# A graph network on one core: the message step of TensorE turned round its gathers, a wider accumulator, deeper record reads, and half of the type one-hots kept in memory

## The chip, the cores and the metric

The kernel runs on one core of one Trainium2 chip. The metric is the device time of one execution in microseconds. The kernel before was run twice, and the median is 5825.34 us (5824.2 to 5826.49). One further execution was profiled.

## What is computed

3125 nodes with 64 features, 100,000 edges sorted by destination, 16 numbers and one of 4 types per edge. Two networks run one after the other, each followed by a residual and a layer norm:

```python
# first network, 3 message steps
for _ in range(3):
    msg = mlp(concat([h[src], h[dst], edge_attr]))        # silu between two matmuls
    agg = segment_sum(msg, dst, n) / max(deg, 1)
    h = h + mlp(concat([h, agg]))
# second network, 3 relational layers (relu behind the first two)
seg = edge_type * n + dst
agg = segment_sum(x[src], seg, 4 * n) / max(count, 1)
x = x @ root + b + einsum('rni,rio->no', agg, W)
```

## The kernel before

Edges are put into 128-edge tiles such that a tile has one block of 128 destination nodes and one span of 256 source nodes. Eight tiles are a group; there are 148 groups (`NG`), and 37 loop turns of four groups (`QUADS`), the group's place in its turn being `u`. Rows are gathered by matmul with a one-hot matrix, and summed the same way. To keep float32 accuracy a value is held as three bf16 parts of 64 columns, so a gathered row has 192 columns (`K3`).

The stages, in order of time:

- **Set-up**: edges are ranked, and 128-edge records (64 numbers and 4 of meta data) are scattered to memory by GpSimd.
- **Meta stage** (L434): SyncE reads all 148 groups of records back, 272 KB each, through four buffers; ScalarE keeps four numbers of each record (L698).
- **Three message layers** (`l` 0 to 2). Per group: TensorE gathers into the PSUM tensor `gat` (3 matmuls for each of 8 tiles, L987 to L990), transposes the destination one-hots (8, L999), loads the next group's table offsets into registers (`load_places`, L952), sums the messages of the group three back (8, L1013), and computes the next group's addresses (`rows_of`, L966 to L978). VectorE adds the three parts and the record (L1385, L1389) and, from layer 1 on, takes off the high part (L1398). ScalarE keeps the transposed one-hots (L720), computes silu twice (L728, L729), makes the middle part (L734) and copies the sums out (L741). GpSimd makes the low part (L561; in layer 0 L558 as well) and adds the sums to the accumulator `macc` (`add_sums`). In layer 0 VectorE also builds the one-hots (L1363, L1364) and the type marks (L1377), and SyncE stores the one-hots; later layers load them.
- **Three relational layers** (`l` 3 to 5). Per group: 16 gather matmuls (L987, L988) and, between them, 32 matmuls (L1026) which sum the rows of the group two back into 4 types of 128 nodes. The one-hots of destination and type, 8 of 128x512 a group in `oh4`, are built by VectorE in each layer (`type_hots`, L1405). ScalarE copies the rows (L750) and the sums (L758), VectorE joins their three parts (L1416, twice a group), GpSimd adds the result to `acc` (L623, twice a group).

Each engine runs its own program in its written order, and semaphores tie them. TensorE's program is fed by a sequencer that also runs the register instructions: `ISA` and `REGISTER_ALU` in the listings, FUSED_REGOPS, ALU_OP, TENSOR_LOAD and COMPARE_BRANCH on "PEldq" in the trace. In `stage` the addresses of the next group are worked out ahead (`pe.lower_ap`), except at the last of a turn's four groups: there the loop's first gathers work out their own, one instruction ahead of a matmul.

Of the kernel before, what the change touches and what calls it, by code (L numbers as in the profile page):

```python
# [14 lines left out]
P = 128  # L15
# [12 lines left out]
def gnn_kernel(nc, x, src, dst, edge_attr, edge_type, W1e, b1e, W2e, b2e, W1n, b1n, W2n, b2n,  # L28
# [35 lines left out]
    hots_d = nc.dram_tensor("hots_d", [NG, P, 3 * GT * P], BF16, kind="Internal").ap()  # L64
    hots_by_group = hots_d.rearrange("g p w -> p g w")
# [6 lines left out]
    with ExitStack() as ctx:  # L72
# [137 lines left out]
        mean_n, at = carve(at, NB * (HID + 1))  # L210
        mean_n = mean_n.rearrange("p (b w) -> p b w", b=NB)
        macc, at = carve(at, NB * REC)
# [19 lines left out]
        hidden, at = carve(at, NP, F32, HID)  # L232
        rows_sb, at = carve(at, TP * P, BF16)
# [86 lines left out]
        meta_loaded = [sem(f"meta_loaded{s}") for s in range(4)]  # L320
# [39 lines left out]
        hots_loaded = [sem(f"hots_loaded{s}") for s in range(4)]  # L360
        ohT_made = sem("ohT_made")
# [37 lines left out]
        def _(sp):  # L399
# [34 lines left out]
            with sp.Fori(0, QUADS) as i:  # L434
                for u in range(4):
                    sp.wait_ge(meta_kept, done(4 * i + u - 4))
                    sp.dma_start(rec_in[u].rearrange("p j w -> p (j w)"),
                                 recs_by_group[:, bass.ds(4 * i + u, 1), :].rearrange("p a w -> p (a w)")
                                 ).then_inc(meta_loaded[u], 16)
# [61 lines left out]
            sp.wait_ge(types_made, done(NG - 1))  # L501
            for l in range(1, 2 * LAYERS):
                if l == LAYERS:
                    sp.wait_ge(turned, done(LAYERS * NG - 1))
                with sp.Fori(0, QUADS) as i:
# [11 lines left out]
        def _(pool):  # L517
# [26 lines left out]
            for l in range(LAYERS):  # L544
# [19 lines left out]
                def add_sums(g, u, i, l=l):  # L564
# [4 lines left out]
                    to = [pool.snap(reg, min_val=0, max_val=REC * (NB - 1)) for reg in regs]  # L569
# [3 lines left out]
                    pool.tensor_tensor(part[:, :, 0:HID], part[:, :, 0:HID], part[:, :, HID:2 * HID], ALU.add  # L573
                                       ).then_inc(part_step, 1)
                    pool.wait_ge(part_step, 3 * n + 1)
                    pool.tensor_tensor(part[:, :, 0:HID], part[:, :, 0:HID], part[:, :, 2 * HID:K3], ALU.add
                                       ).then_inc(part_step, 1)
                    for h in range(2):
                        if l == 0:
                            if h == 1:  # L580
                                pool.wait_ge(part_step, 3 * n + 3)
                            at = macc[:, bass.ds(to[h] + HID, R)]
                            pool.tensor_tensor(at, at, part[:, h, K3:W3], ALU.add)
                        pool.wait_ge(part_step, 3 * n + 2 + h)
                        at = macc[:, bass.ds(to[h], HID)]
                        pool.tensor_tensor(at, at, part[:, h, 0:HID], ALU.add
                                           ).then_inc(part_step if h == 0 else added, 1)
# [13 lines left out]
            for k in range(LAYERS):  # L601
# [6 lines left out]
                with pool.Fori(0, QUADS) as i:  # L608
                    for u in range(4):
                        g = 4 * i + u  # L610
                        m = (LAYERS + k) * NG + g
                        steps = 3 * LAYERS * NG + k * NG + g
# [16 lines left out]
        def _(act):  # L629
# [65 lines left out]
            with act.Fori(0, QUADS) as i:  # L695
                for u in range(4):
                    act.wait_ge(meta_loaded[u], 16 * i + 16)
# [125 lines left out]
        def _(pe):  # L823
# [100 lines left out]
            for l in range(2 * LAYERS):  # L924
# [39 lines left out]
                def rows_of(u, ahead, l=l):  # L964
# [7 lines left out]
                    if ahead:  # L972
                        for pair in rows:
                            for ap in pair:
                                pe.lower_ap(ap)
# [541 lines left out]
```

## Time and profile before

| | us |
|---|---|
| median of 2 runs | 5825.34 |
| the profiled execution's own time | 5822.01 |
| its span, first to last instruction | 5820.3 |
| busy: TensorE / VectorE / ScalarE / GpSimd | 4527.6 / 4312.5 / 2918.4 / 3162.9 |

The busy times are sums over stages with different limits, so they have to be read stage by stage. The stages lie, from the span's start, at about 1326 to 1475 us (meta), 1490 to 2285, 2330 to 2966 and 3007 to 3642 us (message layers), 3690 to 4331, 4409 to 5040 and 5116 to 5747 us (relational layers).

### The profile page before, as it was taken

The page shows a single profiled execution, that of the slowest core. Times are in us where ns is not written, and L with a number is a line of the kernel's source. Part 1 is how long each engine was busy: PE and PEld are TensorE (multiplying, and loading weights), DVE is VectorE, ACT ScalarE, POOL GpSimd, SP SyncE. Part 2 cuts the span into 40 slices and gives each one's busy share as a digit, 9 for nine tenths or more (in the row PEclk, how much of TensorE's full clock was granted, in tenths as well). Part 3 has the DMA queues.
Part 4 walks back from the last instruction along what each step waited for, and adds up shares of the span by engine and source line. Part 5 has one row for each costly group of instructions (what it writes and reads, how often), then busy time and mean ns, then how long its engine had stood idle before and what let it go on. Part 6 is the DMA issues. An engine that isn't in the chain of part 4 may idle for free.

```text
span 5820.3 us, 159662 instructions
## 1 busy us (share of the span) xinstructions
PE 4527.6 (78%) x44470; PEld 3835.9 (66%) x44471; DVE 4312.5 (74%) x9971; ACT 2918.4 (50%) x4551; POOL 3162.9 (54%) x4371
## 2 busy tenths in 40 slices
PE   3666666660577776888878887899999999999998
PEld 2444444440456554777757776699988999889997
DVE  6444444440799996777757776799988999699996
ACT  1111111112455554676756766566655666466663
POOL 1777777770577775666646666233332333233332
PEclk9995555555899998999999999899998999899997
DMA  8111111117899995777747776233322333233331
GB/s 308 29 29 29 29 29 29 29 28 249 296 302 304 303 303 181 248 253 252 250 166 251 254 251 227 78 121 123 123 90 94 121 121 122 76 112 120 122 123 49
DMA packets 336337, 905.20 MB, mean 156 GB/s; under 512 B 69006, under 2 KB 81634, under 8 KB 336281
## 3 DMA queue, kind: packets, MB, share of 16 engines
q1 hardware_dynamic: 295222, 875.81, 45.4%
q0 software_dynamic: 38400, 28.13, 2.7%
q10 hardware_dynamic: 2658, 0.51, 0.0%
q8 instruction: 36, 0.59, 0.0%
q14 instruction: 21, 0.16, 0.0%
HBM read 717.13 MB, written 186.28 MB: 155 GB/s over the span
## 4 chain that ended last, share of the span: by engine, by line
DVE 25%; PE 23%; POOL 22%; issue 19%; DMA 4%; another core or an unknown queue 2%; ACT 2%; DVEq 2%; POOLq 2%; SPq 0%; ACTq 0%
POOL recs L538 14%; DVE arena L1416 12%; DVE arena L1405 11%; PE gat L987 5%; PE sums L1013 4%; PE gat L988 4%; PE gat L990 3%; POOL arena L558 3%; DMA arena<-recs 2%; PE sums L999 2%; ACT arena L734 2%; PE gat L1107 1%; DMA recs<-arena 1%; POOL arena L573 1%
## 5 line engine op out<-in xcount | busy, mean ns | idle before, releaser
L987 PE MATMUL gat<-table,arena 128*128 x7104 | 1769.8, 249 | 354.7 <-DVE arena L1389 170.5
L1026 PE MATMUL sums<-arena 128*128 128x192 bf16 x14208 | 1752.9, 247 | 54.3 <-ACT arena L758 46.4
L988 PE MATMUL gat<-table,arena 128*128 x7104 | 1766.0, 249 | 0.0
L623 POOL TENSOR_TENSOR arena<-arena 128x256 f32 x888 | 741.1, 835 | 1204.0 <-DVE arena L1416 1124.8
L1026 PEld LDWEIGHTS sums<-arena 128*128 128x128 bf16 x14208 | 1192.8, 98 | 150.3 <-ACT arena L758 142.1
L1405 DVE TENSOR_SCALAR arena<-iota_s,meta_t 128x512 bf16<-128x512 int16 x3552 | 1204.6, 398 | 0.0
L538 POOL DMA_INDIRECT recs<-arena x800 | 951.3, 1189 | 368.7 <-issue 368.7
L987 PEld LDWEIGHTS gat<-table,arena 128*128 128x128 bf16 x7104 | 696.1, 98 | 515.6 <-issue 281.6
L758 ACT COPY arena<-sums 128x768 f32<-128x768 f32 x888 | 717.5, 808 | 408.2 <-POOL arena L623 407.8
L990 PE MATMUL gat<-table,arena 128*128 x3552 | 885.0, 249 | 0.0
L1416 DVE TENSOR_TENSOR arena<-arena 128x512 f32<-128x512 f32 x888 | 835.2, 941 | 26.9 <-ACT arena L758 26.2
L750 ACT CAST arena<-gat 128x768 bf16<-128x768 f32 x888 | 711.9, 802 | 190.0 <-PE gat L988 189.7
L1389 DVE TENSOR_TENSOR arena<-arena,gat 128x256 f32<-128x256 f32 x1776 | 751.1, 423 | 61.0
L561 POOL TENSOR_TENSOR arena<-arena 128x512 bf16<-128x512 f32 x444 | 494.3, 1113 | 491.3 <-ACT arena L734 491.3
L988 PEld LDWEIGHTS gat<-table,arena 128*128 128x128 bf16 x7104 | 698.3, 98 | 33.4
L720 ACT COPY arena<-sums 128x1024 bf16<-128x1024 bf16 x444 | 447.9, 1009 | 408.4 <-PE sums L999 408.4
L1385 DVE TENSOR_TENSOR arena<-gat,arena 128x256 f32<-128x256 f32 x888 | 372.3, 419 | 305.4 <-PE gat L990 305.3
L868 PE MATMUL gat<-arena 25*125 25x39 bf16 x800 | 231.9, 290 | 408.2 <-DVE arena L1226 408.2
L683 ACT COPY arena<-gat 25x1000 bf16<-25x1000 bf16 x100 | 98.3, 983 | 834.6 <-PE gat L842 813.9
L1013 PE MATMUL sums<-arena 128*128 128x192 bf16 (+1 forms) x3552 | 374.9, 247 | 134.7 <-issue 66.9
L734 ACT CAST arena<-arena 128x512 bf16<-128x512 f32 x444 | 276.1, 622 | 326.0 <-POOL arena L558 324.3
L868 PEld LDWEIGHTS gat<-arena 25*125 25x125 bf16 x800 | 141.4, 177 | 451.4 <-DVE arena L1226 435.2
(184 smaller groups left out, 6124.8 us busy)
## 6 DMA issues: line engine op xcount, KB each, us to landing
arena<-hots_d SPq DMA_DIRECT2D x296, 768.0 KB, 4.4
arena<-hots_d SPq DMA_DIRECT2D x444, 512.0 KB, 3.5
arena<-recs SPq DMA_DIRECT2D x592, 272.0 KB, 3.6
hots_d<-arena SPq DMA_DIRECT2D x148, 768.0 KB, 6.7
arena<-rows_d SPq DMA_DIRECT2D x148, 512.0 KB, 8.7
recs<-arena SPq DMA_DIRECT2D x1, 40256.0 KB, 111.2
recs<-arena POOLq DMA_INDIRECT x800, 2.9
arena<-in_edge_attr_dram SPq DMA_DIRECT2D x100, 62.5 KB
```

Source lines behind the costliest of these rows:

```text
L538: pool.indirect_dma_start(recs, bass.IndirectOffsetOnAxis(ap=addr_out[s][:, j:j + 1].bitcast(U32), axis=0), rec_out[s][:, j, :], None).the ...
L623: pool.tensor_tensor(at, at, part[:, h, :, 0, :], ALU.add).then_inc(part_step if h == 0 else added, 1)
L750: act.copy(gb[u % 4][:, 4 * h:4 * h + 4, :], gat[:, 1024 * h:1024 * h + 1024].rearrange("p (j w) -> p j w", j=4) [:, :, 0:K3]).then_inc(ga ...
L758: act.copy(part_sum[u % 2][:, h, :, :, :].rearrange("p r m f -> p r (m f)"), accp[h].rearrange("p (r w) -> p r w", r=R)[:, :, 0:K3]).then_ ...
L987: pe.matmul(at, ohT[u][:, 0, tile], rows[j][0], start=True, stop=False)
L988: ins = pe.matmul(at, ohT[u][:, 1, tile], rows[j][1], start=False, stop=l >= LAYERS)
L990: ins = pe.matmul(at, ohT[u][:, 2, tile], dst_rows[j // HT], start=False, stop=True)
L1013: ins = pe.matmul(accp[u % 2][:, at:at + w], oh[u][:, j, :], parts[u][:, j, 0:w], start=j % HT == 0, stop=j % HT == HT - 1)
L1026: ins = pe.matmul(accp[h][:, 256 * r:256 * r + K3], oh4[u][:, t, r * P:(r + 1) * P], gb[u][:, t, :], start=t % HT == 0, stop=t % HT == HT - 1)
L1389: ins = dve.tensor_tensor(z[s][:, tiles, :], z[s][:, tiles, :], found_parts[:, tiles, m * HID:(m + 1) * HID], ALU.add)
L1405: ins = dve.tensor_scalar(oh4[u][:, j, :], iota_s[:], meta_t[:, bass.ds(GT * g + j, 1), PT - HID], None, ALU.is_equal)
L1416: dve.tensor_tensor(part[:, :, 0, :], part[:, :, 0, :], part[:, :, m, :], ALU.add).then_inc(parts_joined, 1)
```

## The change

1. **Message step.** TensorE's loop body in the message layers now begins behind the gathers of a group: register load of the next group's places, transposes, half of the next addresses, sums of three groups back, the other half, and the gathers of the next group. So the last of a turn's four steps works the next addresses out ahead as well. The first four and the last four groups are written out.
2. **Accumulator.** `macc` holds the three parts side by side (192 columns a block, 196 in layer 0 with the counts). GpSimd's `add_sums` is two adds of that width; the parts are joined once a layer, by VectorE, on the whole accumulator.
3. **Meta stage.** Eight buffers in place of four.
4. **Type one-hots.** In the first relational layer SyncE stores tiles 4 to 7 of each group's type one-hots (512 KB). In the two later layers it loads them, and VectorE builds tiles 0 to 3 alone.

```diff
-                    pool.tensor_tensor(part[:, :, 0:HID], part[:, :, 0:HID], part[:, :, HID:2 * HID], ALU.add
-                                       ).then_inc(part_step, 1)
-                    pool.wait_ge(part_step, 3 * n + 1)
-                    pool.tensor_tensor(part[:, :, 0:HID], part[:, :, 0:HID], part[:, :, 2 * HID:K3], ALU.add
-                                       ).then_inc(part_step, 1)
+                    w = W3 if l == 0 else K3
                     for h in range(2):
...
+                        if h == 1:
+                            pool.wait_ge(part_step, n + 1)
+                        at = macc[:, bass.ds(to[h], w)]
+                        pool.tensor_tensor(at, at, part[:, h, 0:w], ALU.add).then_inc(part_step if h == 0 else added, 1)
...
+            def load_types(l, g, u):
+                sp.wait_ge(summed, done(half(l, g - 4, 1)))
+                sp.dma_start(oh4[u][:, HT:GT, :].rearrange("p j w -> p (j w)"),
+                             types_by_group[:, bass.ds(g, 1), :].rearrange("p a w -> p (a w)")
+                             ).then_inc(types_loaded[u], 16)
...
+                with sp.Fori(1, QUADS) as i:
                     for u in range(4):
                         load_hots(l, 4 * i + u, u)
-                        if l < LAYERS:
-                            load_records(l, 4 * i + u, u)
+                        types(4 * i + u - late, (u + 4 - late) % 4)
...
+                def message_step(g, u, i, last=False):
+
+                    known = isinstance(g, int)
+                    if not last:
+                        load_places(g + 1, u + 1)
+                    turn_dst_hots(g, u)
+                    if not last:
+                        rows, dst_rows = offsets(u + 1)
+                        work_out(rows, dst_rows, range(HT))
+                    if not known or g >= LAG:
+                        sum_messages(g - LAG, (u + 4 - LAG) % 4)
+                    if not last:
+                        work_out(rows, dst_rows, range(HT, GT))
+                        gather_messages(g + 1, u + 1, i, rows, dst_rows)
...
                             if parts:
                                 join_parts(g - 4, u, h + 1)
-                            type_hots(g, u, h)
+                            if l == LAYERS or h == 0:
+                                type_hots(g, u, h)
...
-                    ins = dve.tensor_tensor(mean_n[:, :, 0:HID], macc_v[:, :, 0:HID],
+                    step(dve.tensor_tensor(mean, macc_v[:, :, 0:HID], macc_v[:, :, HID:2 * HID], ALU.add))
+                    step(dve.tensor_tensor(mean, mean, macc_v[:, :, 2 * HID:K3], ALU.add))
+                    ins = dve.tensor_tensor(mean, mean,
                                             deg[:, 2, :].unsqueeze(2).to_broadcast([P, NB, HID]), ALU.mult)
```

TensorE's program in message layers, at the start of a loop turn, before. L1062 ends the turn, L970 takes the offsets, L984 waits for the loaded one-hots, L987 to L990 gather; an `ISA` works out one address.

```order
L1013 MATMUL sums<-arena 128x192 x8
L1062 UNCONDITIONAL_BRANCH
L1062 ISA
L970 ISA
L984 ISA
L987 ISA
L987 MATMUL gat<-table,arena 128x192
L988 ISA
L988 MATMUL gat<-table,arena 128x192
L990 ISA
L990 MATMUL gat<-table,arena 128x192
```

The same place after the change (L1134 the loop, L1051 transposes, L1011 to L1025 offsets and addresses, L1065 sums, L1036 the wait, L1039 to L1042 gathers).

```order
L1042 MATMUL gat<-table,arena 128x192
L1134 UNCONDITIONAL_BRANCH
L1134 ISA
L998 TENSOR_LOAD places
L1049 REGISTER_ALU
L1051 MATMUL sums<-ident_b,arena 128x128 x8
L1011 ISA
L1023 ISA
L1025 ISA
L1023 ISA x2
```

The gathers with an instruction ahead of each of 16 matmuls are gone; the turn starts with the register load and the transposes.

The inner steps of a turn, TensorE, before, from the transposes of a group to the next group's first gather.

```order
L999 MATMUL sums<-ident_b,arena 128x128 x8
L952 ISA
L952 TENSOR_LOAD places
L1006 REGISTER_ALU
L1007 REGISTER_ALU
L1013 MATMUL sums<-arena 128x192 x8
L966 ISA
L975 ISA x7
L978 ISA
L984 ISA
L987 MATMUL gat<-table,arena 128x192
```

After, from the register load on.

```order
L998 TENSOR_LOAD places
L1049 REGISTER_ALU
L1051 MATMUL sums<-ident_b,arena 128x128 x8
L1011 ISA
L1023 ISA
L1025 ISA
L1023 ISA x2
L1065 MATMUL sums<-arena 128x192 x8
L1023 ISA
L1025 ISA
L1023 ISA x2
L1036 ISA
```

The register load went from behind the transposes to ahead of them, and of the nine address instructions behind the sums five stand ahead of the sums now; none is dropped.

VectorE in the two last relational layers, before, from one join (L1416) to the second next; L1405 builds a 128x512 type one-hot.

```order
L1416 TENSOR_TENSOR arena<-arena 128x8x64
L1405 ISA
L1405 TENSOR_SCALAR arena<-iota_s,meta_t 128x512
L1405 ISA
L1405 TENSOR_SCALAR arena<-iota_s,meta_t 128x512
L1405 ISA
L1405 TENSOR_SCALAR arena<-iota_s,meta_t 128x512
L1405 ISA
L1405 TENSOR_SCALAR arena<-iota_s,meta_t 128x512
L1412 ISA
L1416 TENSOR_TENSOR arena<-arena 128x8x64
L1405 ISA
```

After (L1500 the joins, L1489 the one-hots), from a group's first join to the next group's.

```order
L1500 TENSOR_TENSOR arena<-arena 128x8x64
L1489 ISA
L1489 TENSOR_SCALAR arena<-iota_s,meta_t 128x512
L1489 ISA
L1489 TENSOR_SCALAR arena<-iota_s,meta_t 128x512
L1489 ISA
L1489 TENSOR_SCALAR arena<-iota_s,meta_t 128x512
L1489 ISA
L1489 TENSOR_SCALAR arena<-iota_s,meta_t 128x512
L1498 REGISTER_ALU
L1500 TENSOR_TENSOR arena<-arena 128x8x64
L1496 ISA
```

Before, four one-hots stood behind each join; after, they stand behind the first join of a group alone, and the second is followed by the next group's first.

## Rows read from the trace of the kernel before

**Rows 1.** Busy time by stretch: meta, message layer 0, message layer 1, relational layer 4.

```profile
core 0: us, PE busy (x) PEld busy (x) DVE busy (x) ACT busy (x) POOL busy (x), PEclk, DMA share, GB/s
1326.00:1475.00 149.00, 0.15 (x1) 0.18 (x2) 0.00 (x0) 32.22 (x148) 0.24 (x1) 0.50 0.87 276
1600.00:2250.00 650.00, 460.90 (x4954) 383.67 (x4952) 629.74 (x1240) 367.15 (x620) 502.39 (x992) 0.98 0.94 303
2400.00:2900.00 500.00, 416.14 (x4747) 359.94 (x4745) 364.02 (x830) 349.46 (x591) 339.06 (x593) 1.00 0.74 252
4500.00:5000.00 500.00, 484.19 (x5572) 451.57 (x5570) 500.00 (x1162) 348.38 (x466) 194.29 (x232) 1.00 0.37 122
```

**Rows 2.** By line, windows of message layers 0, 1 and relational layer 4: first and last start.

```profile
L1364 DVE TENSOR_SCALAR arena<-arena,lane x148: 471/474/1314, 1490.7 to 2257.0; 128x1024 bf16<-128x1024 bf16 x148
L1398 DVE TENSOR_TENSOR arena<-arena x148: 684/686/805, 2334.5 to 2953.6; 128x512 f32<-128x512 f32 x148
L758 ACT COPY arena<-sums x296: 798/805/824, 4409.4 to 5040.3; 128x768 f32<-128x768 f32 x148
```

**Rows 3.** Chain of waits, message layer 1, 2600 to 2622 us (start, us, what).

```profile
2605.96 0.25 PE gat L987
...
2609.34 0.59 issue
2609.93 0.25 PE gat L987
...
2613.30 0.12 issue
2613.42 0.25 PE gat L987
...
2616.45 0.94 issue
...
2618.83 0.26 PE gat L987
```

**Rows 4.** TensorE's sequencer by line in 2609.5 to 2620 us (ns min/median/max, starts).

```profile
L984 PEldq FUSED_REGOPS  x1: 51/51/51, 2609.8 to 2609.8; - x1
...
L997 PEldq ALU_OP  x1: 32/32/32, 2610.5 to 2610.5; - x1
...
L952 PEldq FUSED_REGOPS  x1: 60/60/60, 2611.1 to 2611.1; - x1
L952 PEldq TENSOR_LOAD <-places x1: 1074/1074/1074, 2611.2 to 2611.2; - x1
...
L1062 PEldq COMPARE_BRANCH  x1: 215/215/215, 2612.6 to 2612.6; - x1
L1062 PEldq FUSED_REGOPS  x1: 180/180/180, 2612.9 to 2612.9; - x1
...
L966 PEldq FUSED_REGOPS  x1: 180/180/180, 2617.4 to 2617.4; - x1
...
L975 PEldq FUSED_REGOPS  x7: 74/74/84, 2617.7 to 2618.5; - x7
```

**Rows 5.** Timeline of GpSimd, message layer 0 (start, us, instruction, idle before).

```profile
1906.67 0.46 POOL L573 TENSOR_TENSOR arena<-arena 128x128 f32<-128x128 f32 x1
...
1908.77 1.09 POOL L558 TENSOR_TENSOR arena<-arena 128x512 f32<-128x512 f32 x1
1910.70 1.17 POOL L561 TENSOR_TENSOR arena<-arena 128x512 bf16<-128x512 f32 x1 [0.84 <-ACT arena L734]
```

**Rows 6.** Timelines of relational layers 4 and 5: TensorE, VectorE, GpSimd.

```profile
4600.07 0.49 PE L1026 MATMUL sums<-arena 128*128 128x192 bf16 x4
...
4600.57 0.49 PE L1026 MATMUL sums<-arena 128*128 128x192 bf16 x4
...
5302.04 1.60 DVE L1405 TENSOR_SCALAR arena<-iota_s,meta_t 128x512 bf16<-128x512 int16 x4
5303.56 1.22 DVE L1416 TENSOR_TENSOR arena<-arena 128x512 f32<-128x512 f32 x1
5304.69 1.13 DVE L1405 TENSOR_SCALAR arena<-iota_s,meta_t 128x512 bf16<-128x512 int16 x4
5305.75 0.67 DVE L1416 TENSOR_TENSOR arena<-arena 128x512 f32<-128x512 f32 x1
...
5302.37 0.86 POOL L623 TENSOR_TENSOR arena<-arena 128x256 f32 x1 [2.46 <-DVE arena L1416]
```

**Rows 7.** By line: SyncE's meta loads, and the mean of each message layer.

```profile
L437 SPq DMA_DIRECT2D arena<-recs x148: 332/333/359, 1324.7 to 1470.9; - x148
...
L1464 DVE TENSOR_TENSOR arena<-arena,deg x3: 1824/1824/1826, 2285.6 to 3642.1; 128x1600 f32<-128x1600 f32 x3
```

More of the change, by code:

```diff
@@ L1038, in stage @@
                         gather_ready(g, u, i)
-                    if l < LAYERS:
+                    adds = not known or g >= 2
+                    for j in range(GT):
                         if gathers:
-                            for j in range(GT):
-                                gather_tile(g, u, j, rows, dst_rows)
-                            turn_dst_hots(g, u)
+                            gather_tile(g, u, j, rows, dst_rows)
+                        if adds:
+                            sum_relation(g - 2, (u + 2) % 4, j, i)
+                        if j == 3 and gathers:
@@ L1044, in stage @@
                             load_places(g + 1, u + 1)
-                        if not known or g >= LAG:
-                            sum_messages(g - LAG, (u + 4 - LAG) % 4)
-                    else:
-                        adds = not known or g >= 2
-                        for j in range(GT):
-                            if gathers:
-                                gather_tile(g, u, j, rows, dst_rows)
-                            if adds:
-                                sum_relation(g - 2, (u + 2) % 4, j)
-                            if j == 3 and gathers:
-                                load_places(g + 1, u + 1)
@@ new lines, in _ @@
+                if l < LAYERS:
+                    load_places(0, 0)
+                    gather_messages(0, 0, 0, *rows_of(0, False))
+                    for g in range(4):
+                        message_step(g, g, 0)
+                    with pe.Fori(1, QUADS - 1) as i:
+                        for u in range(4):
+                            message_step(4 * i + u, u, i)
+                    for g in range(NG - 4, NG):
+                        message_step(g, g % 4, 0, last=g == NG - 1)
+                    for g in range(NG, NG + LAG):
+                        sum_messages(g - LAG, (g - LAG) % 4)
+                else:
+                    load_places(0, 0)
+                    at = None
+                    for g in range(4):
+                        at = stage(g, g, 0, at, last=g == 3)
+                    with pe.Fori(1, QUADS) as i:
+                        at = None
+                        for u in range(4):
+                            at = stage(4 * i + u, u, i, at, last=u == 3)
+                    for g in range(NG, NG + 2):
+                        stage(g, g % 4, QUADS)
```

147 lines of the change are left out of this document (95 added, 52 removed).

## The prediction

> **What bounds the kernel now.** I read the busy times by stretch first [rows 1], then the period of a group in each layer [rows 2], then, in the layer where no engine is busy throughout, the chain of waits and TensorE's sequencer [rows 3, 4].
>
> Each layer is 148 equal groups, so a layer costs 148 times its period. From first and last start [rows 2]: message layer 0 (2257.0 - 1490.7) / 147 = 5.21 us, layer 1 (2953.6 - 2334.5) / 147 = 4.21 us (layer 2 repeats it), relational layer 4 630.9 us over 147 groups and a bit, 4.28 us (layers 3 and 5 repeat it). The meta stage is 149 us.
>
> - *Meta*: the DMA engines are busy 0.87 [rows 1], with only waits of the four buffers between; SyncE needs 0.33 us to issue a load [rows 7], 49 us in all, and ScalarE is busy for 32 us.
> - *Layer 0*: VectorE is busy 630 of 650 us and the DMA engines 0.94 [rows 1]. GpSimd goes round in a closed chain: adds from 1906.67 to 1908.77 us, L558, 0.84 us of waiting for ScalarE, L561, and the adds again [rows 5].
> - *Layers 1 and 2*: no engine is full. In 500 us, 119 groups, VectorE is busy 3.07 us a group, ScalarE 2.94, GpSimd 2.85. The chain shows who sets the pace: TensorE, in "issue", waiting for nothing but its own sequencer: 0.59 us ahead of the gathers of an inner step, 0.94 us ahead of the sums in the first step of a turn [rows 3]. Steps run 3.97 us (from 2605.96), 3.49 (from 2609.93) and 5.41 us (from 2613.42, the first of a turn). The array itself needs less: six matmuls of 192 columns take 0.50 us back to back [rows 6], 0.083 each; 24 gathers are 2.0 us, 8 sums 0.66, 8 transposes of 128 columns by the ratio 0.44, together 3.1 us.
> - *Relational layers*: VectorE is busy 500.00 of 500 us, TensorE 484 [rows 1]. VectorE is the pace, and TensorE stands right behind it: 48 matmuls at 0.083 are 3.98 us.
>
> **The change part by part.**
>
> *Message step, layers 1 and 2.* The number of address instructions stays; what changes is what they stand behind. Clock the new inner step from its first gather. In the trace the gathers start at 2609.93, the sequencer has handed on all 24 at 2610.5 (L997) and 8 transposes at 2611.1 (L952) [rows 4]. So it runs ahead: at 2610.5 about 7 of 24 gathers have gone through the array. After the change the register load comes right there, at +0.57 us: 0.12 to get to it, 1.07 itself, 0.15 for what follows, so it ends at +1.9, under the gathers, which end at +2.0. Transposes run to +2.45. Five address instructions follow: the first takes 0.24 (L966 at 2617.4, next at 2617.7), the others 0.133 (seven starts from 2617.7 to 2618.5) [rows 4], 0.77 with 0.15 for the waits: sums start at +2.85, 0.4 late. The other four and a wait are 0.63, nearly all under the sums (0.66): next gather at +3.5. The first step of a turn has the branch too, 0.215 and 0.18 us [rows 4] and hand-overs, 0.6 together, and nothing covers it: 4.05. A turn is 3 x 3.5 + 4.05 = 14.55 us where it was 4 x 4.21 = 16.85; 2.3 us x 37 turns x 2 layers = **-170 us**. Late next is VectorE at 3.07 us busy with its hand-overs, some 3.2, so it does not take the gain back by its own work. Bounds: the array's and VectorE's 3.2 us (-300), and no gain within inner steps (rival 2, -33).
>
> [...]
>
> *Layer 0.* TensorE isn't the pace there, so the step gives nothing. GpSimd's adds shrink: 2.10 us from 1906.67 to 1908.77 now [rows 5]; two adds of 196 columns then, each between 0.46 us (128 columns [rows 5]) and 0.86 (256 [rows 6]), so 1.3 to 1.7 and the chain 4.4 to 4.8 us. What is late next are the DMA engines: 5.21 x 0.94 = 4.90 us with no gap at all. I take 5.04, halfway, since a queue is hardly ever without gaps: 0.17 x 148 = **-25 us** (0 to -46, and -90 if the engines have more to give than their busy share says).
>
> *Accumulator, layers 1 and 2.* GpSimd isn't late (2.85 of 4.21 us), so shorter adds give nothing. The joining moved to VectorE: two passes more over 128x1600 numbers in each message layer, on the path between the last add and TensorE's transposes, 1.82 us each as the pass there now [rows 7]: 6 x 1.82 = **+11 us**. The larger clear of `macc` lies under the node update.
>
> *Meta.* 149 x 0.87 = 130 us is the floor by the busy share; I take 133, **-16 us** (0 to -19).
>
> *Type one-hots.* In layers 4 and 5 four of eight L1405 go. They are the four that cost 1.60 us, as one of them stands still while GpSimd's L623 of 0.86 us runs; the other four cost 1.13 [rows 6]. VectorE falls to some 1.13 + 1.22 + 0.67, with hand-overs about 3.2 us. TensorE becomes the pace at 3.98, and I add 0.07 for the first step of a turn, whose gathers still carry their addresses: 4.05. (4.28 - 4.05) x 296 = **-68 us** (-30 to -89). The loads double the traffic: 122 GB/s x 4.28 us is 0.52 MB a group; 1.04 MB in 4.05 us are 258 GB/s, where layers 1 and 0 moved 252 and 303 [rows 1]. SyncE gets a wait for `summed` of the group four back, with the next load of gather one-hots queued behind it; that wait ends in the same step as the one for `gathered` ahead of it, so nobody is held. Layer 3 stores as much and stays VectorE's: 0 (to +5 for its wait on the stores, four groups old).
>
> *Sum*, against the profiled execution's 5822.0: -16 - 25 - 170 + 11 - 68 = -268, 5554; the median of the runs is 3.3 us above the profiled one: **5557 us**, 4.6% less. Two per cent, 117 us, is about what a measurement of this kernel tells from no change.
>
> **Rivals.**
>
> 1. *GpSimd holds up VectorE in layers 1 and 2.* An L1416 of 128x512 that starts inside an L623 takes 1.22 us, and 0.67 otherwise [rows 6]. L1398 has the same form, and now meets only short adds (684 to 805 ns [rows 2]); the new adds last some 0.66 us. Held by one in each group, VectorE's 3.2 us become 3.85, a turn 15.4: the gain falls from 170 to 107, **5620 us**. Against it: L1398 may fall between adds as it does now. [...]
> 2. *Moved, not shortened.* If the sequencer's total is the bound, inner steps stay at 3.97 us and only the first step's surplus goes: 3 x 3.97 + 4.5 = 16.4, a gain of 33 us, **5694 us**. For it: no instruction was dropped from an inner step. Against: the sequencer reached L997 early and then stood behind a full queue, time that the load would fill.
> 3. *Layer 0 follows GpSimd's chain* to 4.6 us: -90 for -25, **5492 us**. Against: 0.94 busy.
> 4. *Slower: the register load is not covered.* If the sequencer got to it only when the gathers are through, the step is 2.0 + 1.34 + 0.92 + 0.63 = 4.9 us, a turn 4 x 4.9 + 0.6 = 20.2: +248 where I have -170, **5975 us**. It decides when the lead falls below about 0.7 us; the rows show 1.4 (17 pairs at 0.083).
> [...]
>
> **How the numbers follow.** Forecast 0.64, rival 1 0.12, rival 2 0.10, rival 3 0.07, rival 4 0.04, rival 5 0.03. The range of 5465 to 5655 takes in the forecast with its bounds, and rivals 1 and 3, and leaves out 0.17. Faster by over 2%: all but rival 4 and half of rival 2, which lies at the limit of 5709: 0.91; within 2% 0.05; slower 0.04.
>
> **What would show it.** In layers 1 and 2 starts of L1398's successor 3.6 us apart, "issue" ahead of the sums of some 0.4 us and almost none ahead of the gathers. In layer 0 a period near 5.0 with DMA share above 0.95. In layers 4 and 5 VectorE at about 0.8, and TensorE's matmuls without gaps. In the meta stage a share near 1. The forecast is wrong if the TENSOR_LOAD starts later than 0.7 us behind the first gather, if L1398 takes over 1 us, or if TensorE waits for type one-hots.

## The result and the profile after

The changed kernel takes 5584.76 us (median of 2 runs, 5573.7 to 5595.81), 0.9587 of the time before (95% interval 0.9505 to 0.9669): 240.6 us less, where 268 were forecast. The profiled execution is the one of 5573.7 us, with a span of 5572.0, 248.3 us under that of before.

Busy time by stretch, answering [rows 1]: meta, message layer 0, message layer 1, relational layer 4.

```profile
core 0: us, PE busy (x) PEld busy (x) DVE busy (x) ACT busy (x) POOL busy (x), PEclk, DMA share, GB/s
1325.00:1400.00 75.00, 0.00 (x0) 0.00 (x0) 0.00 (x0) 21.92 (x101) 0.00 (x0) 0.50 1.04 382
1550.00:2200.00 650.00, 481.95 (x5049) 394.16 (x5050) 629.22 (x1261) 388.13 (x631) 467.20 (x508) 0.97 0.94 308
2350.00:2800.00 450.00, 393.53 (x4701) 353.78 (x4701) 358.92 (x823) 347.22 (x587) 304.92 (x353) 1.00 0.82 278
4300.00:4800.00 500.00, 500.00 (x5966) 487.14 (x5964) 346.08 (x748) 375.30 (x498) 208.66 (x249) 1.00 0.72 261
```

By line, first and last start, answering [rows 2] (layer 0, layer 1, layer 4).

```profile
L1448 DVE TENSOR_SCALAR arena<-arena,lane x148: 473/818/1460, 1448.9 to 2204.0; 128x1024 bf16<-128x1024 bf16 x148
L1482 DVE TENSOR_TENSOR arena<-arena x148: 682/684/918, 2278.4 to 2839.3; 128x512 f32<-128x512 f32 x148
L802 ACT COPY arena<-sums x296: 798/805/807, 4240.1 to 4830.8; 128x768 f32<-128x768 f32 x148
```

Read against [rows 2], as the prediction read them:

| | before | after | saved | forecast |
|---|---|---|---|---|
| start of layer 0 | 1490.7 | 1448.9 | 42 | 16 |
| layer 0, us a group | 5.21 | (2204.0 - 1448.9) / 147 = 5.14 | 11 | 25 |
| layer 1 (2 repeats it) | 4.21 | (2839.3 - 2278.4) / 147 = 3.82 | 58 each, 117 | 170 |
| layer 4 (5 repeats it) | 4.28 | 590.7 / 147.5 = 4.00 | 40 each, 80 | 68 |
| two joins a layer | | +3.6 each | -11 | -11 |

The sum is 239 of the 248 us; layer 3 did not move. Two terms came out larger than forecast and the two of the message layers smaller, so the total lies nearer to the forecast than its parts do. That is luck, not working: the largest term alone missed by 53 us.

The chain of waits in layer 1, answering [rows 3] (start, us, what), shows that the message step still waits for TensorE's sequencer, now ahead of the transposes (L1051) as well as of the sums (L1065).

```profile
2564.30 0.64 issue
2564.93 0.62 PE sums L1051 x8
2565.55 0.37 issue
2565.92 0.82 PE sums L1065 x8
...
2570.60 0.08 PE gat L1042
2571.18 0.09 PE gat L1039
2572.18 0.24 issue
2572.42 0.62 PE sums L1051 x8
2573.04 0.28 issue
```

The register load (L998) in three steps of that turn, answering [rows 4]; the steps' first gathers start at 2562.14, 2566.58 and 2570.01. The first of them is the first of the loop turn.

```profile
L998 PEldq TENSOR_LOAD <-places x1: 1076/1076/1076, 2563.7 to 2563.7; - x1
...
L998 PEldq FUSED_REGOPS  x1: 60/60/60, 2567.1 to 2567.1; - x1
L998 PEldq TENSOR_LOAD <-places x1: 1077/1077/1077, 2567.2 to 2567.2; - x1
...
L998 PEldq FUSED_REGOPS  x1: 60/60/60, 2571.1 to 2571.1; - x1
L998 PEldq TENSOR_LOAD <-places x1: 1074/1074/1074, 2571.2 to 2571.2; - x1
```

VectorE beside it: L1473 ends the reading of half a group out of `gat`; these are the second halves.

```profile
2562.17 0.88 DVE L1473 TENSOR_TENSOR arena<-arena,gat 128x256 f32<-128x256 f32 x2
...
2565.65 0.87 DVE L1473 TENSOR_TENSOR arena<-arena,gat 128x256 f32<-128x256 f32 x2
...
2570.08 0.88 DVE L1473 TENSOR_TENSOR arena<-arena,gat 128x256 f32<-128x256 f32 x2
```

In the step that begins at 2566.58 the load comes 0.6 us behind the first gather, as forecast: VectorE had ended the reading just before (2566.52). In the next it comes at +1.2, just behind 2570.96, where VectorE is through with the second half of the group before, and TensorE's own gathers into that half start again (2571.18). The step after that has it at +0.7. In the first step of the turn it comes at +1.6: the sequencer's next instruction after the gathers starts at 2563.16, 0.1 us behind the end of VectorE's reading (2563.05), and the loop's branch takes another 0.54 us. The lengths of the four steps follow: 4.44 us where the load comes at +1.6 (forecast 4.05), 3.43 and 3.53 where it comes at +0.6 and +0.7 (forecast 3.5), and 3.96 where it comes at +1.2 (forecast 3.5).

GpSimd in layer 0, answering [rows 5] (start, us, instruction, idle before):

```profile
1904.25 1.17 POOL L610 TENSOR_TENSOR arena<-arena 128x512 bf16<-128x512 f32 x1 [0.84 <-ACT arena L778]
1906.23 0.72 POOL L627 TENSOR_TENSOR arena<-arena 128x196 f32 x1 [0.81 <-issue]
1907.13 0.59 POOL L627 TENSOR_TENSOR arena<-arena 128x196 f32 x1 [0.19 <-POOL arena L627]
1907.72 1.17 POOL L607 TENSOR_TENSOR arena<-arena 128x512 f32<-128x512 f32 x1
```

The adds are shorter, 1.49 us from 1906.23 to 1907.72 where they were 2.10, but 0.81 us of waiting for no semaphore stands ahead of them, while VectorE builds its one-hots.

VectorE in layer 4, answering [rows 6]: one row of four one-hots a group, with waits between.

```profile
4504.32 1.26 DVE L1500 TENSOR_TENSOR arena<-arena 128x512 f32<-128x512 f32 x1 [1.17 <-ACT arena L802]
4505.51 1.13 DVE L1489 TENSOR_SCALAR arena<-iota_s,meta_t 128x512 bf16<-128x512 int16 x4
4506.56 0.68 DVE L1500 TENSOR_TENSOR arena<-arena 128x512 f32<-128x512 f32 x1
```

### The profile page after: what moved, and what is told of

The parts are those of the page before. It is cut to its first block, busy times and chain, and to the rows that moved or that the text cites. A ratio compares the mean times of both kernels' runs of the same rounds, so it can differ in the third digit from the quotient of the medians.

```text
span 5572.0 us, 155284 instructions
## 1 busy us (share of the span) xinstructions
PE 4466.4 (80%) x44470; PEld 3849.3 (69%) x44471; DVE 3856.5 (69%) x8795; ACT 2936.1 (53%) x4551; POOL 3019.0 (54%) x3187
## 4 chain that ended last, share of the span: by engine, by line
PE 44%; DVE 20%; POOL 15%; issue 13%; DMA 4%; another core or an unknown queue 2%; DVEq 1%; ACT 0%; POOLq 0%; SPq 0%; ACTq 0%
POOL recs L587 15%; PE sums L1086 14%; PE gat L1039 8%; PE gat L1040 7%; DVE arena L1500 4%; PE sums L1065 4%; DVE arena L1489 4%; PE gat L1042 4%; PE sums L1051 3%; DVE arena L1473 3%; DVE arena L1447 2%; DVE arena L1469 2%; DMA arena<-recs 2%; DVE arena L1448 2%
## 5 line engine op out<-in xcount | busy, mean ns | idle before, releaser
L1039 PE MATMUL gat<-table,arena 128*128 x7104 | 1772.6, 250 | 106.7 <-DVE arena L1473 60.4
L663 POOL TENSOR_TENSOR arena<-arena 128x256 f32 x888 | 727.4, 819 | 1140.3 <-DVE arena L1500 1061.1
L1086 PEld LDWEIGHTS sums<-arena 128*128 128x128 bf16 x14208 | 1206.1, 98 | 70.2 <-ACT arena L802 48.1
L1500 DVE TENSOR_TENSOR arena<-arena 128x512 f32<-128x512 f32 x888 | 764.1, 860 | 401.5 <-ACT arena L802 401.0
L1042 PE MATMUL gat<-table,arena 128*128 x3552 | 889.7, 250 | 0.0
L1039 PEld LDWEIGHTS gat<-table,arena 128*128 128x128 bf16 x7104 | 701.3, 99 | 207.4 <-DVE arena L1473 108.0
L610 POOL TENSOR_TENSOR arena<-arena 128x512 bf16<-128x512 f32 x444 | 525.9, 1184 | 542.0 <-ACT arena L778 542.0
L1473 DVE TENSOR_TENSOR arena<-arena,gat 128x256 f32<-128x256 f32 x1776 | 746.8, 421 | 60.9
L1489 DVE TENSOR_SCALAR arena<-iota_s,meta_t 128x512 bf16<-128x512 int16 x2368 | 780.5, 389 | 0.0
L627 POOL TENSOR_TENSOR arena<-arena 128x192 f32 (+1 forms) x888 | 626.4, 705 | 132.9 <-POOL arena L627 83.3
L1469 DVE TENSOR_TENSOR arena<-gat,arena 128x256 f32<-128x256 f32 x888 | 370.6, 417 | 196.4 <-PE gat L1042 196.1
L1065 PE MATMUL sums<-arena 128*128 128x192 bf16 (+1 forms) x3552 | 369.9, 247 | 139.7 <-issue 106.9
```

The source lines that it names most:

```text
L627: pool.tensor_tensor(at, at, part[:, h, 0:w], ALU.add).then_inc(part_step if h == 0 else added, 1)
L663: pool.tensor_tensor(at, at, part[:, h, :, 0, :], ALU.add).then_inc(part_step if h == 0 else added, 1)
L1039: pe.matmul(at, ohT[u][:, 0, tile], rows[j][0], start=True, stop=False)
L1042: ins = pe.matmul(at, ohT[u][:, 2, tile], dst_rows[j // HT], start=False, stop=True)
L1086: ins = pe.matmul(accp[h][:, 256 * r:256 * r + K3], oh4[u][:, t, r * P:(r + 1) * P], gb[u][:, t, :], start=t % HT == 0, stop=t % HT == HT - 1)
L1473: ins = dve.tensor_tensor(z[s][:, tiles, :], z[s][:, tiles, :], found_parts[:, tiles, m * HID:(m + 1) * HID], ALU.add)
```

## The experiments

All are changes to the changed kernel, and "more" or "less" is against its 5584.76 us. Its two runs lie 22 us apart, so single differences of ten or twenty microseconds rest on the periods read from the traces and not on these totals.

### One part undone at a time

**The message step as before**, all else as after (`message_step` left out, the old order put back):

```diff
+                        gather_ready(g, u, i)
+                        for j in range(GT):
+                            gather_tile(g, u, j, rows, dst_rows)
+                        turn_dst_hots(g, u)
+                        load_places(g + 1, u + 1)
...
+                    sum_messages(g - LAG, (u + 4 - LAG) % 4)
+                    return rows_of(u + 1, True) if gathers and not last else None
```

> The changed kernel with TensorE's message step as before, all other parts kept. Theory (the step is worth what layers 1 and 2 gained): their period goes back from 3.82 to 4.2 us, 117 us, about 5700, layer 0 unmoved. Rival (the accumulator has a share in the gain, through shorter work of GpSimd): the period is 4.0 to 4.1, 5640 to 5670.

Measured: 5720.87 us (5718.93 to 5722.82), 0.981 of before [0.9788, 0.9831], 136 us more. Layers 1 and 2 take 4.23 us a group again, as the theory had it and not the rival; layer 0, which was to stay, takes 5.27. The step is worth 0.41 x 296 = 122 us in layers 1 and 2, with the other parts in place.

**GpSimd joins the parts per group again**, on top of VectorE's two passes:

```diff
+                    pool.tensor_tensor(part[:, :, 0:HID], part[:, :, 0:HID], part[:, :, HID:2 * HID], ALU.add
+                                       ).then_inc(part_step, 1)
...
-                        pool.tensor_tensor(at, at, part[:, h, 0:w], ALU.add).then_inc(part_step if h == 0 else added, 1)
+                        pool.tensor_tensor(at, at, part[:, h, 0:HID], ALU.add
+                                           ).then_inc(part_step if h == 0 else added, 1)
```

> The changed kernel with GpSimd's short adds as before (parts joined in each group), the accumulator's layout and VectorE's two joins a layer kept. Theory (in layers 1 and 2 GpSimd is not in the loop that sets the step): 3.82 us stay there; layer 0 goes back from 5.14 to 5.2, 10 us, about 5595. Rival 1 of the prediction (the longer adds hold VectorE): the step falls to 3.65 and the time to about 5545.

Measured: 5638.83 us (5634.63 to 5643.03), ratio 0.9669 [0.9646, 0.9692], 54 us more. Layers 1 and 2 take 3.87 us for 3.82, layer 0 5.36. Neither the theory (3.82, 5595 us) nor the rival (3.65, 5545 us) came out: the short adds help everywhere, also where GpSimd was not late.

**Four record reads in flight**:

```diff
-                sp.wait_ge(meta_kept, done(g - 8))
+                sp.wait_ge(meta_kept, done(g - 4))
```

> The changed kernel with four record reads in flight in the meta stage instead of eight, and nothing else. Theory: the 40 us that the stretch up to message layer 0 lost (16 were forecast from a busy share of 0.87) all come from the reads in flight, so the share was no ceiling: about 5625 us, with the stage at 276 GB/s again. Rival: 16 to 19 us from the reads and the rest from elsewhere in the set-up: about 5603 us.

Measured: 5626.01 us (5623.82 to 5628.21), ratio 0.9641 [0.9555, 0.9727], 41 us more. In its trace layer 0 starts at 1493.2 us, for 1448.9 with eight and 1490.7 before, so the reads in flight are the whole gain of the stretch. The stage, in the window of 1325 to 1400 us:

```profile
1325.00:1400.00 75.00, 0.00 (x0) 0.00 (x0) 0.00 (x0) 15.23 (x70) 0.00 (x0) 0.50 0.86 269
```

The same 16 engines move 269 GB/s at a share of 0.86 and 382 at 1.04, so the share of 0.86 was no ceiling of the rate.

**No stored type one-hots**: VectorE builds all eight in each relational layer.

```diff
-                            if l == LAYERS or h == 0:
+                            if True:
                                 type_hots(g, u, h)
```

> The changed kernel without the stored type one-hots: VectorE builds all eight of a group in all three relational layers, nothing is stored or loaded for them. Theory: layers 4 and 5 go back from 4.01 to 4.28 us a group and layer 3 does not move, 2 x 148 x 0.27 = 80 us more: about 5665 us. Rival: TensorE's other order or GpSimd gave part of it, or the store costs layer 3 some of what it gives later: under 60 us more, below 5645 us.

Measured: 5664.23 us (5662.24 to 5666.21), ratio 0.9707 [0.962, 0.9793], 79.5 us more. All three relational layers take 4.28 us, as the theory had it; the stores cost layer 3 nothing.

### What holds the register load

**The load ahead of the second half's gathers.** It moves among the group's own gathers, ahead of the wait for VectorE (`gat_read`) that the second half has:

```diff
                         gather_tile(g, u % 4, j, rows, dst_rows)
+                        if j == 3:
+                            load_places(g + 1, u + 1)
...
-                    if not last:
-                        load_places(g + 1, u + 1)
```

> The changed kernel, with the register load of the next group's places moved in the message layers from behind all gathers of a group to between its two halves, ahead of the wait for VectorE's reading. Theory (the sequencer cannot pass that wait, so the load starts at the later of 0.55 us behind the first gather and VectorE's second read): the load now starts 0.1 to 0.2 us behind the first gather in every step, the second half of the gathers stands some 0.4 us, but the step falls from 3.82 to about 3.6 us in layers 1 and 2, 63 us in all: about 5520. Rival (GpSimd's longer adds hold VectorE, and so the step): the step stays at 3.8 and the time at 5585.

**The same, one tile later** (`j == 4`), which puts that wait and three matmuls ahead of the load.

> The same load one tile further on: behind the first gather matmuls that carry the wait for VectorE's reading. Theory (the wait holds the sequencer): in the steps in which VectorE is late the load still starts about 1 us behind the first gather, and layers 1 and 2 stay at 3.7 to 3.8 us a group, 5555 to 5585. Rival (only the queue's room holds the sequencer, a waiting matmul does not): the load starts within 0.3 us of the first gather in every step, and as only 9 matmuls stand behind it, the step falls to 3.4, 5465.

Measured: 5473.99 us (5468.72 to 5481.36), ratio 0.9383 [0.9367, 0.94], for `j == 3`; 5622.67 (5617.72 to 5627.62), ratio 0.9641 [0.9618, 0.9664], for `j == 4`. One tile is three matmuls, 0.25 us of the array; it changes the kernel by 149 us, 0.49 us a group in layers 1 and 2: they take 3.47 us with `j == 3` and 3.96 with `j == 4`, which is worse than the 3.82 of the changed kernel. Both expectations had the mechanism, and both missed the size (3.6, and 3.7 to 3.8). The trace of `j == 4`, two steps of layer 1: the sequencer's load and the VectorE instruction that ends the reading.

```profile
2501.39 0.88 DVE L1473 TENSOR_TENSOR arena<-arena,gat 128x256 f32<-128x256 f32 x2
...
2505.58 0.87 DVE L1473 TENSOR_TENSOR arena<-arena,gat 128x256 f32<-128x256 f32 x2
```

```profile
L998 PEldq FUSED_REGOPS  x1: 60/60/60, 2502.3 to 2502.3; - x1
...
L998 PEldq FUSED_REGOPS  x1: 60/60/60, 2506.5 to 2506.5; - x1
```

VectorE ends at 2502.27 and 2506.45; the register work starts at 2502.3 and 2506.5, and so in the next step (2510.21, 2510.3). It is the same in all 114 steps between 2350 and 2800 us: the register work starts 0.05 to 0.06 us behind the end of VectorE's reading, while its distance to the step's first gather goes from 0.23 to 1.12 us. So the load follows VectorE's reading, and not the number of gathers that the array has taken: the sequencer does not get past three matmuls of which the first has a wait that is not met. In the changed kernel, where the load stands behind all the gathers, the register work of 58 of the 88 inner steps in that window begins 0.10 to 0.13 us behind that reading; in the other 30, where it ended earlier, 0.52 to 0.53 us behind the first gather. With `j == 3` the load starts 0.2 us before or behind the step's first gather, and layer 1 looks different:

```profile
2350.00:2750.00 400.00, 376.96 (x4614) 348.96 (x4612) 372.29 (x808) 347.43 (x579) 292.82 (x347) 1.00 0.91 307
```

```profile
L1473 DVE TENSOR_TENSOR arena<-arena,gat 128x256 f32<-128x256 f32 x462 | 194.3, 421 | 15.9
L1482 DVE TENSOR_TENSOR arena<-arena 128x512 f32<-128x512 f32 x115 | 99.7, 867 | 0.2
L1469 DVE TENSOR_TENSOR arena<-gat,arena 128x256 f32<-128x256 f32 x231 | 96.0, 416 | 11.7 <-PE gat L1042 8.0
```

(By line, VectorE, that window: busy us, mean ns | idle before.) No "issue" is left among TensorE's waits between 2400 and 2700 us, only waits for VectorE. A group takes 3.47 us, of which VectorE is busy (194.3 + 99.7 + 96.0) / 115.5 = 3.38. By these waits VectorE is now the pace; no run took work from it to test that. L1482 takes 867 ns on average where its median was 684: the sign of rival 1, once the slack is gone.

### What sets layer 0

**The subtraction L607 on VectorE**, as in layers 1 and 2:

```diff
-                    if l == 0:
-                        pool.wait_ge(msg_ready, done(n))
...
-                        pool.tensor_tensor(left[s], msg[s], parts[u][:, :, 0:HID], ALU.subtract).then_inc(left_made, 1)
...
-                        if l > 0 and h == 1 and (not isinstance(g, int) or g > 0):
+                        if h == 1 and (not isinstance(g, int) or g > 0):
```

> The changed kernel, with one pass of message layer 0, the subtraction that takes the high part off the message (L607, 128x512 numbers, 1.2 us a group), moved from GpSimd to VectorE, which does it in layers 1 and 2 already (682 ns there). Theory: in layer 0 (5.14 us a group, where I had forecast 5.04) VectorE and GpSimd shut each other out, so VectorE's 0.97 busy is partly standing still inside its own instructions while GpSimd's run; take 1.2 us of GpSimd's work away and pay 0.7 us on VectorE, and the period falls to some 4.6 to 4.8 us, 148 x 0.34 to 0.54 = 50 to 80 us less: about 5520 us. Rival: VectorE is full with its own work; then a pass more makes 5.14 + 0.68 = 5.82 us, 100 us more: about 5685 us. A second rival, the DMA engines set the period (busy share 0.94): no change, 5585 us.

Measured: 5658.3 us (5653.77 to 5658.69), ratio 0.9697 [0.963, 0.9763], 73 us more; 5.71 us a group. The theory (5520 us) fell, and the time lies nearer to the first rival (5685): 1.2 us off GpSimd gave VectorE next to nothing, and the added pass cost it nearly in full.

**GpSimd's adds between its two subtractions** (layer 0 alone, those of one group further back):

```diff
                         pool.tensor_tensor(left[s], msg[s], parts[u][:, :, 0:HID], ALU.subtract).then_inc(left_made, 1)
+                    if between is not None:
+                        between()
                     pool.wait_ge(mid_made, done(n))
...
+                            low_part(4 * i + u - 1, (u + 3) % 4,
+                                     lambda u=u, i=i: add_sums(4 * i + u - 5, (u + 3) % 4, i))
```

> The changed kernel; in message layer 0 alone GpSimd's two adds to the accumulator stand between its subtractions L607 and L610 (those of the group five back instead of four), where it now waits 0.84 us for ScalarE's middle part; no work is added or dropped. Taking L607 off GpSimd had cost 73 us instead of gaining: VectorE paid the pass in full. So my theory now is that the two engines go round together: GpSimd's circle (L607 1.17, wait 0.84, L610 1.17, held 0.8 to 1.0 by VectorE's one-hots, two adds with 0.19 between them 1.4, in sum 5.1 to 5.5 us) sets the pace, and VectorE's own work is some 4.3 us with its hand-overs. With the wait filled the circle is 4.3 to 4.7 us: 148 x 0.4 to 0.6 = 60 to 90 us less, about 5510 us. Rival 1: VectorE's own instructions and those that GpSimd takes from it stay the same in sum wherever the adds stand, and VectorE is the pace: within 15 us of 5585. Rival 2: the DMA engines end it at 5.14 x 0.94 = 4.83 us: 46 us less, about 5540 us with a DMA share near 1.

Measured: 5538.61 us (5536.23 to 5540.39), ratio 0.9514 [0.9498, 0.953], 46 us less; 4.87 us a group. The theory (5510 us) and rival 1 (within 15 us of 5585) missed. It is the size of rival 2, but not its reason: the DMA share stayed at 0.95 while the rate rose from 308 to 325 GB/s, and in the next run it reached 341 at 0.98.

**The adds of layer 0 cut to 4 columns**:

```diff
-                    w = W3 if l == 0 else K3
+                    w = 4 if l == 0 else K3
```

> The changed kernel with GpSimd's adds of message layer 0 cut to 4 columns of 196, which leaves out nearly all of that layer's sums and counts. In six kernels layer 0's period has been 3.8 us and what VectorE's four instructions between SBUF operands (three one-hots, the type marks) took above their least durations, 1.1 to 1.6 us. Theory: the period is this sum, and the second part is GpSimd's time that falls on them; with 1.1 us less of 3.7 us of GpSimd's work it falls from 1.34 to 0.8 or 1.0 us, the period to 4.6 to 4.8 us and stays 3.8 + the held time to within 0.05: 50 to 80 us less, about 5520 us. Rival: the DMA engines or TensorE set the period, and VectorE's long instructions are what its spare time looks like; then the period stays at 5.1 us whatever the held time is: 5585 us.

Measured: 5497.87 us (5497.5 to 5498.23), ratio 0.9433 [0.9414, 0.9451], 87 us less; 4.67 us a group. This kernel leaves out 192 of 196 columns of layer 0's sums, so its output is not that of the networks, and the time is no gain to be had; the instructions that follow are the same.

VectorE by line in layer 0 (busy us, mean ns | idle before), after, with the short adds, and with L607 on VectorE: the three one-hots of a group (L1447 twice, L1448; in the last kernel L1442, L1443) and the type marks (L1461, L1456).

```profile
L1473 DVE TENSOR_TENSOR arena<-arena,gat 128x256 f32<-128x256 f32 x504 | 212.0, 421 | 17.3
L1447 DVE TENSOR_SCALAR arena<-arena,lane 128x1024 bf16<-128x1024 bf16 x252 | 184.2, 771 | 3.5 <-issue 0.2
...
L1448 DVE TENSOR_SCALAR arena<-arena,lane 128x1024 bf16<-128x1024 bf16 x126 | 97.7, 775 | 0.0
L1461 DVE TENSOR_TENSOR arena<-iota_r,arena 128x32 bf16<-128x32 f32 x127 | 79.7, 627 | 0.0
```

```profile
L1473 DVE TENSOR_TENSOR arena<-arena,gat 128x256 f32<-128x256 f32 x429 | 180.5, 421 | 14.7
L1447 DVE TENSOR_SCALAR arena<-arena,lane 128x1024 bf16<-128x1024 bf16 x214 | 164.9, 811 | 2.9
...
L1448 DVE TENSOR_SCALAR arena<-arena,lane 128x1024 bf16<-128x1024 bf16 x107 | 62.8, 587 | 0.0
L1461 DVE TENSOR_TENSOR arena<-iota_r,arena 128x32 bf16<-128x32 f32 x107 | 25.9, 242 | 0.0
```

```profile
L1442 DVE TENSOR_SCALAR arena<-arena,lane 128x1024 bf16<-128x1024 bf16 x208 | 175.4, 882 | 6.2 <-issue 6.2
...
L1443 DVE TENSOR_SCALAR arena<-arena,lane 128x1024 bf16<-128x1024 bf16 x104 | 86.3, 830 | 0.0
...
L1456 DVE TENSOR_TENSOR arena<-iota_r,arena 128x32 bf16<-128x32 f32 x105 | 32.2, 307 | 0.0
```

The least durations of these are 473 and 176 ns. What they take above that, 2 x (L1447 - 473) + (L1448 - 473) + (L1461 - 176), is taken as the time that VectorE stands still inside them ("held"), here in us a group as means over groups 10 to 140 of each kernel:

| kernel | period | held | period - held |
|---|---|---|---|
| before | 5.25 | 1.43 | 3.82 |
| after | 5.14 | 1.33 | 3.81 |
| message step as before | 5.27 | 1.46 | 3.81 |
| joins per group | 5.40 | 1.59 | 3.81 |
| L607 on VectorE | 5.75 | 1.31 | 4.44, with the added pass of 0.6 |
| adds between | 4.90 | 1.09 | 3.81 |
| adds of 4 columns | 4.67 | 0.86 | 3.81 |

In all of them layer 0 is 3.8 us of VectorE and what is held. By itself that is little more than bookkeeping, as VectorE is busy 0.96 to 0.97 of the layer in each kernel. What tells is that the period moved with the held time when only GpSimd's work was moved or cut; the rival, that the long instructions are only what spare time looks like, would have kept the period. A round of GpSimd's own is not the pace either: with L607 on VectorE GpSimd is busy 0.43 of the time, for 0.72, and the period is longer. And between 1600 and 2100 us every one of these instructions that took over 0.1 us more than its least overlapped an instruction of GpSimd: 191 before, 207 after, 137 with the adds between, 107 with adds of 4 columns. The four and two instructions a group that read PSUM (L1473, L1469) take about 421 and 414 ns in each kernel, whatever GpSimd does. That is why moving L607 gave nothing: 0.91 of its 1.20 us ran beside those. In the changed kernel, from 1500 to 2200 us, the 416 of 544 L1473 that overlapped an instruction of GpSimd took 420 to 424 ns, and the other 128 took 420 to 422. The 225 of 272 L1447 that overlapped one took from 473 to 1478 ns, 836 on average, and the other 47 took 473 to 487. Why the one-hots are held and those that read `gat` are not, no run shows.

### Both together

**The early load and the adds between**, the two edits above in one kernel:

> Both in one: the register load of the message step among the gathers, ahead of the second half of them, and GpSimd's adds of layer 0 between its two subtractions. If the two gains are of different layers they add up: 5474 - 75 = about 5400 us by the theory of the last run, 5474 by its rival 1, 5428 by its rival 2.

Measured: 5451.81 us (5445.52 to 5459.48), ratio 0.9363 [0.9348, 0.9379]. Layers 1 and 2 are at 3.47 us, but layer 0 at 5.06 for 4.87, so the sum of the two gains (5428 us) was not reached.

**The early load in layers 1 and 2 alone**:

```diff
+                        if l > 0 and j == 3:
+                            load_places(g + 1, u + 1)
...
-                    if not last:
+                    if l == 0 and not last:
                         load_places(g + 1, u + 1)
```

> As the last run, but the register load stands among the gathers in message layers 1 and 2 alone; in layer 0 it stays where the change put it, since there the early load took 5.19 us a group where the change took 5.14, and with the moved adds 5.07 where the moved adds alone took 4.90. Theory: the gains are of different layers and add up, 5538.6 - 2 x 148 x (3.815 - 3.463) = about 5435 us. Rival: layer 0's period follows from the meeting of VectorE and GpSimd and differs from kernel to kernel by chance; then 5452 us, as before.

Measured: 5433.97 us (5425.77 to 5434.74), ratio 0.9319 [0.9306, 0.9332], as the sum of the parts had it; layer 0 4.90, layers 1 and 2 3.47. This is the fastest kernel, 2.7% under the changed one. With the early load in layer 0 as well, its period less the held time is 5.07 - 1.18 = 3.89 us; what adds the 0.08 there was not followed up.

## Why the prediction was right or wrong

The direction, the range and the places of the gain were right, but the step that carries the largest term was not: the step of TensorE's program was worth 117 to 122 us in layers 1 and 2, and the stored one-hots 80. Four terms of the sum were off.

- **Message step: the term was mis-sized, -117 for -170.** The step that failed is "after the change the register load comes right there, at +0.57 us". It came at +0.6 and +0.7 us in two steps of the turn shown, which took the forecast 3.5 us, and at +1.2 and +1.6 in the others, where the sequencer was held by the second half's unmet wait on VectorE. So what followed, transposes, five addresses, sums, came later too: these two steps took 3.96 and 4.44 us, nearly what rival 2 gave to all of them, and the loop gathers, VectorE, load, addresses, gathers ran at 3.82 us for 3.64. The prediction's own sign of being wrong, a TENSOR_LOAD later than 0.7 us behind the first gather, is there in both. It had seen VectorE only as an engine with work of its own, and left out that TensorE's wait for VectorE also stops the register work behind it. The trace of before had a hint: in the step of [rows 4] VectorE's reading ended at 2610.35, 0.1 us ahead of L997 (VectorE's row stands below this list). The prediction read the late handing on of the 8 transposes there as a full queue. The experiment with `j == 3` against `j == 4` decides for a held sequencer where the load of the changed kernel is late; why the transposes of before were handed on late, when that wait had been met, and how deep the queue is, stays open. Late next was to be VectorE at "some 3.2": with the load out of the way its busy time is 3.38, of which L1482's longer mean is 0.18, and the step 3.47.
- **Meta: -42 for -16.** The step that failed is "149 x 0.87 = 130 us is the floor by the busy share". Eight reads in flight moved 382 GB/s, where the share of 0.87 had moved 276 [rows 1].
- **Layer 0: -11 for -25, in this execution.** Two kernels with the same code in layer 0 (the ones with four reads and without stored one-hots) took 5.23 and 5.24 us, no less than the 5.21 of before; the two runs of the changed kernel lie 22 us apart, twice this term. So the gain there is not clear of nothing. Its 5.04 us stood halfway because "a queue is hardly ever without gaps", the author's estimate, which no row shows. "What is late next are the DMA engines" failed: it is VectorE, busy 629 of 650 us before and after, of whose 5.14 us a group 1.33 are held; the DMA engines had more to give (325 GB/s with the adds between, for 308), and the sign of a share above 0.95 did not come. The shorter adds let GpSimd meet other instructions of VectorE (L1448 775 ns for 474 [rows 2], L1461 627 ns where L1377, the same before, took 1071), not fewer. "The step gives nothing" there is not safe either: with the new step and the joins per group layer 0 took 5.36 us, more than before. That may be the step or the other parts; no run has the step alone.
- **Type one-hots: -80 for -68.** TensorE became the pace, as forecast: 500.00 of 500 us, three steps of a turn at 3.96 us, which is 48 matmuls, and the fourth, with the first gathers' addresses, takes some 0.25 us more, 0.06 a group for 0.07. VectorE fell to 0.69 of the time (forecast about 0.8), and DMA moved 261 GB/s (forecast 258).
- **Accumulator, layers 1 and 2: +11 held for the joins**, 1.82 us each as below; "shorter adds give nothing" did not: 0.05 us a group, 16 us in two layers, by the experiment that puts the joins back.

```profile
L1553 DVE TENSOR_TENSOR arena<-arena x3: 1824/1824/1824, 2228.8 to 3472.2; 128x1600 f32<-128x1600 f32 x3
```

VectorE's reading in the step of [rows 4], kernel before:

```profile
2609.47 0.88 DVE L1389 TENSOR_TENSOR arena<-arena,gat 128x256 f32<-128x256 f32 x2
```

Of the rivals, 2 and 4 are refuted by the period, 3.82 us where they had 4.1 and 5.05; what two of the four steps have in common with rival 2 is said above. The 17 pairs of rival 4 are the gathers that, by the prediction's estimate, the array had still to do at 2610.5 us, each with its weight load ([rows 1] count 4747 on PE and 4745 on PEld in layer 1). No run shows what rival 5, with its chance of 0.03, took: the shortest period of layers 1 and 2 in any of them is 3.47 us. Rival 1 (5620 us) isn't what cost the gain: its sign, L1482 near 1.2 us, is not there (median 684 ns), and the new adds sped the layers up. Rival 3 was half right in its way for layer 0, GpSimd and not DMA, but GpSimd acts by holding VectorE's instructions (1.33 us a group), and the changed kernel did not reach the 4.6 us.

## What to carry to other kernels

Place slow sequencer work, such as the register load of 1.07 us here, ahead of the first instruction whose wait can come late: ahead of that wait the kernel took 5474 us, and one tile later, with the waiting matmul ahead of the load, 5623, so standing early in the engine's program was not enough. Where VectorE is busy all the time beside GpSimd (0.97 of layer 0 here), compare each instruction's mean with its least duration. The sum of the differences, 1.33 us a group here, is an estimate of the most that can be won; cutting the adds won 0.47 of it, and moving them 0.24. Moving GpSimd's work helped only where that work fell on those instructions: L607, 1.2 us moved, left 1.31. The DMA engines' busy share of 0.86 was no floor for the time here: with four reads in flight they moved 269 GB/s, and with eight 382.

## What was not expected of the hardware

- Three matmuls of which the first has an unmet wait are enough to hold the register work behind them on TensorE's sequencer: in 114 of 114 steps it began 0.05 to 0.06 us behind VectorE's release. One tile's place is 5474 against 5623 us.
- With 8 in place of 4 reads of 272 KB in flight the engines moved 382 GB/s in place of 269, and the profile's share went over 1 (1.04).
- The time that VectorE is held is not proportional to GpSimd's work: 1.2 us of it moved away left VectorE's held time where it was (1.31 for 1.33), and 0.8 us cut elsewhere (two adds of 0.66 us became 0.24) lowered it by 0.47 us.
